# The shift of each layer norm as per partition products on GpSimd instead of one instruction on VectorE

## The chip, the cores and the metric

The kernel runs on 8 cores of one Trainium2 chip. Each core does its own 16 of 128 graphs and the cores exchange nothing. The metric is the device time in microseconds of the slowest core, from one launch. Five engines of a core matter here: TensorE (PE; its weight loads are PEld), VectorE (DVE), ScalarE (ACT), GpSimd (POOL) and the queue of SyncE that issues DMAs. Each engine works through its own instructions in their written order and waits on semaphores of the others.

## The reference, cut to what matters

`x` is 128 graphs of 128 nodes with 256 features, `adj` a 128 x 128 matrix for each graph. Four layers follow one another, each behind a layer norm and a relu, each added to `x`:

```python
h = jnp.maximum(_layernorm(x, axis=-1), 0.0)          # (x - m) / sqrt(v + eps)
x = x + _L0_gnn_ref(h, adj, ...)   # relu of T(T h W2 + h W1) + h W0 + b, T = rows of adj * exp(leaky(s_i + s_j)), normalised
h = jnp.maximum(_layernorm(x, axis=-1), 0.0)
x = x + _L1_gnn_ref(h, adj, W)     # relu of [h, mean over adj of h] W
h = jnp.maximum(_layernorm(x, axis=-1), 0.0)
x = x + _L2_gnn_ref(h, adj, k, b)  # relu of D (adj + I) D h K + b, D = 1/sqrt(row sum)
h = jnp.maximum(_layernorm(x, axis=-1), 0.0)
x = x + _L3_gnn_ref(h, adj, w, a)  # attention with tanh, then A h w
```

## The kernel before

A core's 16 graphs are 8 pairs (p = 0 to 7, G = 2 graphs each); the 128 nodes lie in the 128 partitions. The four layers are called 0, 2, 3 and 4 in the names, and the pairs run through them staggered: while pair 7 is still in layer 0, pair 2 is in layer 3. What each engine does when is written out by hand: for each engine a table (`PE_ORDER`, `ACT_ORDER`, `DVE_ORDER`, `POOL_ORDER`) gives for every step and pair a place in that engine's queue, and `in_order` sorts it. A tuple in a table means that the two graphs of the pair are done apart.

The layer norm of layer s and pair p is a chain over three engines:

- `stats` and `aggr` on VectorE (L629, L635): mean and variance of each node, for each graph, into `moments`.
- `vare` on VectorE (L640): variance plus eps, both graphs in one instruction, 128x2.
- `rstd` on GpSimd (L391): that to the power of -1/2, 128x2, both graphs at once.
- for layer 3 also `gscale` on GpSimd (L398): `gcn_scale`, which is rstd times `dh`, the root of the degree.
- `shift` on VectorE (L645): minus mean times rstd (layer 3: times `gcn_scale`), both graphs at once; it waits for GpSimd.
- `normalise` on ScalarE (L469): h is the relu of scale times x plus shift, one instruction of 128x256 for each graph. It waits for the shift alone.

What else the prediction names: `trans` on GpSimd (L404) scales the attention matrix of layer 0 by `rrow` (VectorE, L668), which follows `att` (VectorE, L661); TensorE turns `trans` in the step `trT` (L822). `gt` on GpSimd (L435) adds the two parts of `adj_gcn_t`, which the step `agg3` on TensorE (L828) multiplies with h of layer 3. `al4` on GpSimd (L442) makes `alpha_t` for `agg4` (L828). `wlo` on GpSimd (L386) splits weights. `gpre` on VectorE (L710) empties the PSUM bank of the step `wgcn`, which the step `turn2` of pair 7 (L817) then takes. `x1`, `x2`, `x3` on VectorE (L676) add a layer's result to x. `score4` on VectorE (L720) makes s4 of layer 4, which the step `s4row` on TensorE (L822) spreads over a row; then follow tanh, Prelu and exp on ScalarE, `al4`, `agg4`, a hi/lo split of its result (L558, L700), the products with the last weights, and `y` (L743), which is stored.

Each wait stands in the code as `wait(engine, name, count)`, ahead of the step's first instruction.

Of the kernel before, what the change touches and what calls it, by code (L numbers as in the profile page):

```python
# [7 lines left out]
ALU = mybir.AluOpType  # L8
# [5 lines left out]
G = 2  # L14
# [81 lines left out]
    "wlo_d": [14, 19, 20],  # L96
    "ulo": [15],
# [19 lines left out]
    "gpre": [133, 150, 153, 155, 195, 230, 236, 241],  # L117
# [52 lines left out]
def in_order(timetable):  # L170

    found = []
    for step, places in timetable.items():
        for p, at in enumerate(places):
            if isinstance(at, tuple):
                found += [(at[b], step, p, b, b + 1) for b in range(G)]
            else:
                found.append((at, step, p, 0, G))
    return [unit[1:] for unit in sorted(found)]


def graph_layers(nc, x, adj, w, wv_t, w_att_t, small, bk, b_gcn, out):
# [9 lines left out]
    with ExitStack() as ctx:  # L192
        def sb(name, shape, dt=F32):
            return ctx.enter_context(nc.sbuf_tensor(name, shape, dt))
# [38 lines left out]
        stats = sb("stats", [P, 5, pairs, G, 6])  # L233
        moments = sb("moments", [P, 5, pairs, G, 2])
        var_eps = sb("var_eps", [P, 5, pairs, G])
        rstd = sb("rstd", [P, 5, pairs, G])
        shift = sb("shift", [P, 5, pairs, G])
        gcn_scale = sb("gcn_scale", [P, pairs, G])
# [76 lines left out]
        def wait(engine, name, count):  # L315

            if count > 0:
                engine.wait_ge(done[name], count)  # L318
# [7 lines left out]
        def _(sp):  # L326
# [11 lines left out]
            def load_small(*_):  # L338
                sp.dma_start(small_sb[:, :], small).then_inc(done["small_in"], 16)

            def load_wv(*_):
                sp.dma_start(wv_t_sb[:, :, :], wv_t).then_inc(done["wv_in"], 16)

            def load_bias(*_):
                wait(sp, "bias_zero", 1)
                sp.dma_start(bias_f32[0:2 * n_bk, :], bk).then_inc(done["bias_in"], 16)
# [20 lines left out]
        def _(pool):  # L367
# [21 lines left out]
            def inv_std(s, p, lo, hi):  # L389
                wait(pool, f"var_eps{s}", G * p + hi)  # L390
                pool.tensor_tensor(rstd[:, s, p, lo:hi], var_eps[:, s, p, lo:hi], minus_half[:, 0:hi - lo], ALU.pow)\  # L391
                    .then_inc(done[f"rstd{s}"], hi - lo)

            def gscale(p, lo, hi):

                wait(pool, "rstd3", G * p + hi)
                wait(pool, "dh", G * p + hi)
                pool.tensor_tensor(gcn_scale[:, p, lo:hi], rstd[:, 3, p, lo:hi], dh[:, p, lo:hi], ALU.mult)\  # L398
                    .then_inc(done["gcn_scale"], hi - lo)

            def trans_(p, lo, hi):
                wait(pool, "rrow0", G * p + hi)
                wait(pool, "trans_t_ps", G * (p - RING) + hi)
                pool.tensor_tensor(trans[:, p % RING, lo:hi, :], alpha0[:, p % RING, lo:hi, :], per_row(rrow0[:, p, lo:hi]),  # L404
                                   ALU.mult).then_inc(done["trans"], hi - lo)
# [39 lines left out]
            def sc4(p, lo, hi):  # L445
                wait(pool, "rrow4", G * p + hi)
                pool.tensor_tensor(scale4[:, p, lo:hi], rrow4[:, p, lo:hi], deg[:, p, lo:hi], ALU.mult).then_inc(done["scale4"], hi - lo)  # L447

            steps = {"wlo": wlo, "gscale": gscale, "trans": trans_, "deg1": deg1, "dh": dh_, "am": am,
                     "self": selfm, "resc": resc, "gt": gt, "al4": al4, "sc4": sc4}  # L450
            for step, p, lo, hi in in_order(POOL_ORDER):
                if step.startswith("rstd"):
                    inv_std(int(step[-1]), p, lo, hi)
                elif step == "wlo":
                    wlo(p + DVE_SPLITS)
                else:
                    steps[step](p, lo, hi)
# [136 lines left out]
        def _(dve):  # L594
# [45 lines left out]
                dve.tensor_scalar(var_eps[:, s, p, lo:hi], moments[:, s, p, lo:hi, 1], LN_EPS, None, ALU.add)\  # L640
                    .then_inc(done[f"var_eps{s}"], hi - lo)

            def shift_(s, p, lo, hi):
                wait(dve, "gcn_scale" if s == 3 else f"rstd{s}", G * p + hi)
                dve.scalar_tensor_tensor(out=shift[:, s, p, lo:hi], in0=moments[:, s, p, lo:hi, 0], scalar=-1.0,  # L645
                                         in1=(gcn_scale if s == 3 else rstd[:, s])[:, p, lo:hi], op0=ALU.mult,
                                         op1=ALU.mult).then_inc(done[f"shift{s}"], hi - lo)

            def h0lo(p, lo, hi):
                wait(dve, "h0t_hi", G * p + hi)  # L650
                wait(dve, "hw2_ps", G * (p - RING) + hi)
                wait(dve, "hw10_ps", G * (p - RING) + hi)
                dve.tensor_tensor(h0t_lo[:, p % RING, :, lo:hi, :], by_chunk("turn0", p, lo, hi), h0t_hi[:, p % RING, :, lo:hi, :].bitcast(F32),
                                  ALU.subtract).then_inc(done["h0t_lo"], hi - lo)
# [82 lines left out]
            def y_(p, lo, hi):  # L737
# [3 lines left out]
                for b in range(lo, hi):  # L741
# [8 lines left out]
                     **{f"x{s}": lambda p, lo, hi, s=s: residual(s, p, lo, hi) for s in (1, 2, 3)},  # L750
                     **{f"a{s}lo": lambda p, lo, hi, s=s: agg_lo_sub(s, p, lo, hi) for s in (3, 4)},
                     **{f"{name}{s}": lambda p, lo, hi, s=s, part=part: part(s, p, lo, hi) for s in LAYERS
                        for name, part in (("stats", stats_), ("aggr", aggr), ("vare", vare), ("shift", shift_))}}
            for step, p, lo, hi in in_order(DVE_ORDER):
                steps[step](p, lo, hi)

# [260 lines left out]
```

## Time and profile before

| | us |
|---|---|
| median of 3 runs | 159.77 (159.71 to 160.3) |
| the profiled execution, its own time | 160.19 |
| its span on the slowest core (core 2) | 158.4 |
| PE busy | 147.6 (93%) |
| DVE busy | 113.9 (72%) |
| ACT busy | 93.7 (59%) |
| POOL busy | 66.9 (42%) |

The busy share of each engine in 40 slices of the span shows PE at 9 tenths or more in slices 2 to 24; the DVE row is at 9 in most slices near the end of the span. A busy PE counts pipelined matmuls whose ends are modelled, so waits within a row of matmuls can hide in it. In a timeline a row gives start, duration, engine, line, operation and operands; "xN" is N instructions merged, and the bracket at the end is the idle time of that engine just before, with the work that ended it.

### The profile page before, as it was taken

The numbers are of one execution on the slowest core, as the hardware profiler recorded it, in microseconds if no ns is written. First come the engines' busy times: TensorE is split into PE (matmuls) and PEld (weight loads), VectorE is DVE, ScalarE is ACT, GpSimd is POOL, SyncE is SP. The second block draws the span as 40 slices with busy tenths as digits, with TensorE's granted clock in tenths as the row PEclk, the third lists the DMA queues.
The fourth block names the chain that finished last, engine by engine and source line by source line (L and its number), as shares of the span: only waits on it lengthen the run. The fifth ranks groups of instructions, "written<-read, shape, count | busy, mean of one in ns | idle before, by whom it ended". The sixth has DMA issues, their size and how long they took to land. (4 is left out here: it accounts for less than half of the span.)

```text
span 158.4 us, 3268 instructions; the slowest of 8 cores (157.1 to 158.4 us)
## 1 busy us (share of the span) xinstructions
PE 147.6 (93%) x908; PEld 131.4 (83%) x908; DVE 113.9 (72%) x429; ACT 93.7 (59%) x216; POOL 66.9 (42%) x131
## 2 busy tenths in 40 slices
PE   7999999999999999999999996999699999949992
PEld 7989889888898888878999985878588998939891
DVE  0347556685994286167576998779789999999793
ACT  3157576496786472476787303956755758367820
POOL 3210060055794864931922506854504271624230
PEclk9999999999999999999999999999999999996998
DMA  4899994000000000000000000000000012002115
GB/s 63 178 271 228 307 240 146 2 0 0 4 2 2 0 0 4 0 0 0 4 2 0 2 0 0 0 4 0 2 0 6 0 66 68 4 0 68 66 66 199
DMA packets 6253, 7.94 MB, mean 50 GB/s; under 512 B 726, under 2 KB 4188, under 8 KB 6236
## 3 DMA queue, kind: packets, MB, share of 16 engines
q1 hardware_dynamic: 6092, 7.62, 17.6%
q8 instruction: 7, 0.11, 0.3%
q10 hardware_dynamic: 144, 0.13, 0.2%
q14 instruction: 10, 0.08, 0.2%
HBM read 5.65 MB, written 2.10 MB: 49 GB/s over the span
## 5 line engine op out<-in xcount | busy, mean ns | idle before, releaser
L391 POOL TENSOR_TENSOR rstd<-var_eps,minus_half 128x2 f32<-128x2 f32 (+1 forms) x34 | 23.2, 684 | 57.2 <-DVE var_eps L640 55.9
L469 ACT ACTIVATE h_of<-xs,shift,rstd 128x256 f32<-128x256 f32 x48 | 26.1, 596 | 13.7 <-DVE shift L645 13.3
L629 DVE BATCH_NORM_STATS2 stats<-xs 128x6 f32<-128x256 f32 x64 | 23.3, 411 | 7.3 <-DMA xs<-in_x 7.3
L810 PE MATMUL banks<-wts_hi,agg_hi 128*128 128x256 f32 x64 | 19.1, 299 | 0.3 <-DVE agg_lo L700 0.3
L810 PE MATMUL banks<-wts_hi,agg_lo 128*128 128x256 f32 x64 | 18.2, 285 | 0.0
L810 PE MATMUL banks<-wts_lo,agg_hi 128*128 128x256 f32 x64 | 18.2, 284 | 0.0
L645 DVE SCALAR_TENSOR_TENSOR shift<-moments,rstd 128x2 f32<-128x2 f32 (+1 forms) x26 | 8.6, 333 | 9.1 <-POOL rstd L391 9.0
L810 PE MATMUL banks<-wts_hi,h0t_hi 128*128 128x512 f32 x32 | 13.4, 418 | 0.0
L810 PE MATMUL banks<-wts_hi,h2t_hi 128*128 128x512 f32 x32 | 13.0, 407 | 0.0
L810 PEld LDWEIGHTS banks<-wts_hi,agg_hi 128*128 128x128 f32 x64 | 12.3, 192 | 0.8 <-issue 0.5
L558 ACT CAST agg_hi<-banks 128x512 fp32r<-128x512 f32 (+1 forms) x17 | 9.3, 557 | 6.3 <-issue 3.7
L676 DVE SCALAR_TENSOR_TENSOR xs<-banks,xs 128x512 f32<-128x512 f32 x16 | 10.7, 684 | 3.0 <-issue 2.4
L810 PE MATMUL banks<-wts_hi,h2t_lo 128*128 128x512 f32 x32 | 12.6, 395 | 0.0
L810 PE MATMUL banks<-wts_hi,h0t_lo 128*128 128x512 f32 x32 | 12.6, 395 | 0.0
L810 PE MATMUL banks<-wts_lo,h2t_hi 128*128 128x512 f32 x32 | 12.6, 394 | 0.0
L810 PE MATMUL banks<-wts_lo,h0t_hi 128*128 128x512 f32 x32 | 12.6, 393 | 0.0
L404 POOL TENSOR_TENSOR trans<-alpha,rrow 128x256 f32<-128x256 f32 x8 | 5.3, 670 | 17.1 <-issue 8.2
L553 ACT COPY hw_agg<-banks 128x512 f32<-128x512 f32 x8 | 4.7, 587 | 13.2 <-PE banks L810 10.2
L810 PEld LDWEIGHTS banks<-wts_lo,agg_hi 128*128 128x128 f32 x64 | 12.4, 193 | 0.0
L810 PEld LDWEIGHTS banks<-wts_hi,agg_lo 128*128 128x128 f32 x64 | 12.2, 191 | 0.0
L817 PE MATMUL banks<-ident,h_of 128*128 128x128 f32 x64 | 9.9, 280 | 2.1 <-DVE gcn_sum L710 1.7
L700 DVE TENSOR_TENSOR agg_lo<-banks,agg_hi 128x512 fp32r<-128x512 f32 (+1 forms) x17 | 10.7, 646 | 0.5 <-ACT agg_hi L558 0.5
(106 smaller groups left out, 400.0 us busy)
## 6 DMA issues: line engine op xcount, KB each, us to landing
xs<-in_x SPq DMA_DIRECT2D x7, 256.0 KB, 7.1
wts<-in_w SPq DMA_DIRECT2D x7, 256.0 KB, 8.0
out<-xs SPq DMA_DIRECT2D x7, 256.0 KB, 2.1
adj_sb<-in_adj SPq DMA_DIRECT2D x8, 128.0 KB, 7.1
xs<-in_x SPq DMA_DIRECT2D x2, 128.0 KB, 3.0
wv_t_sb<-in_wv_t SPq DMA_DIRECT2D x1, 256.0 KB, 7.1
w_att_t_sb<-in_w_att_t SPq DMA_DIRECT2D x1, 256.0 KB, 7.2
gcn_bias_row<-in_b_gcn SPq DMA_DIRECT2D x1, 128.0 KB, 6.8
```

What stands on the lines that cost most here:

```text
L391: pool.tensor_tensor(rstd[:, s, p, lo:hi], var_eps[:, s, p, lo:hi], minus_half[:, 0:hi - lo], ALU.pow)\
L404: pool.tensor_tensor(trans[:, p % RING, lo:hi, :], alpha0[:, p % RING, lo:hi, :], per_row(rrow0[:, p, lo:hi]), ALU.mult).then_inc(done["tr ...
L469: last = act.activation(h_of[s][:, p % RING, b, :], xs[:, p, b, :], ACT.Relu, bias=shift[:, s, p, b:b + 1], scale=scale[:, p, b:b + 1])
L553: act.copy(hw_agg[:, p % RING, lo:hi, :], of_graphs("wL1", p, lo, hi, 0, feat)).then_inc(done["hw_agg"], hi - lo)
L558: act.copy(agg_hi[:, s - 3, p % RING, :, lo:hi, :], by_chunk(f"agg{s}", p, lo, hi)).then_inc(done[f"agg{s}_hi"], hi - lo)
L629: last = dve.bn_stats(stats[:, s, p, b, :], xs[:, p, b, :])
L645: dve.scalar_tensor_tensor(out=shift[:, s, p, lo:hi], in0=moments[:, s, p, lo:hi, 0], scalar=-1.0, in1=(gcn_scale if s == 3 else rstd[:, s ...
L676: dve.scalar_tensor_tensor(out=xs[:, p, lo:hi, :], in0=change, scalar=0.0, in1=xs[:, p, lo:hi, :], op0=ALU.max, op1=ALU.add).then_inc(done ...
L700: dve.tensor_tensor(agg_lo[:, s - 3, p % RING, :, lo:hi, :], by_chunk(f"agg{s}", p, lo, hi), agg_hi[:, s - 3, p % RING, :, lo:hi, :].bitca ...
L810: last = pe.matmul(dst, left[:, c, b, :], right(c), start=(first and c == 0 and i == 0), stop=(closes and c == chunks - 1 and i == 2), ski ...
L817: last = pe.transpose(by_chunk(step, p, b, b + 1)[:, c, 0, :], h_of[s][:, p % RING, b, c * P:(c + 1) * P], ident[:, :])
```

## The change

The shift moves from VectorE to GpSimd. `shift_` and its four rows in `DVE_ORDER` are gone. GpSimd's `inv_std` calls a new `move` right behind the power (for layer 3 it is `gscale` that calls it, behind `gcn_scale`), which waits for its own engine's result and then issues one `tensor_scalar` for each graph, 128x1: mean times rstd (a scalar for each partition) times -1. `POOL_ORDER` is unchanged; the two products are part of the step ahead of them.

```diff
@@ DVE_ORDER @@
-    "shift0": [(5, 8), 11, 30, 33, 51, 62, 99, 121],
-    "shift2": [74, 75, 94, 96, 128, 167, 189, 193],
-    "shift3": [113, 114, 134, 135, 173, 209, 226, 228],
-    "shift4": [147, 169, 176, 199, 217, 243, 248, (257, 262)],
@@ gpsimd @@
                 pool.tensor_tensor(rstd[:, s, p, lo:hi], var_eps[:, s, p, lo:hi], minus_half[:, 0:hi - lo], ALU.pow)\
                     .then_inc(done[f"rstd{s}"], hi - lo)
+                if s != 3:
+                    move(s, p, lo, hi)
+
+            def move(s, p, lo, hi):
+
+                scale, name = (gcn_scale, "gcn_scale") if s == 3 else (rstd[:, s], f"rstd{s}")
+                wait(pool, name, G * p + hi)
+                for b in range(lo, hi):
+                    last = pool.tensor_scalar(shift[:, s, p, b:b + 1], moments[:, s, p, b, 0:1], scale[:, p, b:b + 1],
+                                              -1.0, ALU.mult, ALU.mult)
+                last.then_inc(done[f"shift{s}"], hi - lo)
@@ gscale @@
                     .then_inc(done["gcn_scale"], hi - lo)
+                move(3, p, lo, hi)
@@ vector @@
-            def shift_(s, p, lo, hi):
-                wait(dve, "gcn_scale" if s == 3 else f"rstd{s}", G * p + hi)
-                dve.scalar_tensor_tensor(out=shift[:, s, p, lo:hi], in0=moments[:, s, p, lo:hi, 0], scalar=-1.0,
-                                         in1=(gcn_scale if s == 3 else rstd[:, s])[:, p, lo:hi], op0=ALU.mult,
-                                         op1=ALU.mult).then_inc(done[f"shift{s}"], hi - lo)
```

On VectorE, between the two `agg_lo` of layer 3 (pairs 2 and 3) and the attention of pair 7 (`alpha0`, with its row sums `row0`), before:

```order
L700 TENSOR_TENSOR agg_lo<-banks,agg_hi 128x512 [waits res3_ps,agg3_hi] x2
L645 SCALAR_TENSOR_TENSOR shift<-moments,rstd 128x2 [waits rstd4]
L661 ISA alpha0,row0<-e0,adj_sb 128x128 [waits e0,adj_landed7,trans]
L661 ISA row0 128x1
L661 ISA alpha0,row0<-e0,adj_sb 128x128
L661 ISA row0 128x1
L689 RECIPROCAL rdeg<-deg_max 128x2 [waits deg_max]
```

and after, in the same place:

```order
L702 TENSOR_TENSOR agg_lo<-banks,agg_hi 128x512 [waits res3_ps,agg3_hi] x2
L663 ISA alpha0,row0<-e0,adj_sb 128x128 [waits e0,adj_landed7,trans]
L663 ISA row0 128x1
L663 ISA alpha0,row0<-e0,adj_sb 128x128
L663 ISA row0 128x1
L691 RECIPROCAL rdeg<-deg_max 128x2 [waits deg_max]
```

The instruction that waited there for GpSimd's `rstd4` is gone, and nothing took its place on this engine.

On GpSimd, ahead of the `adj_gcn_t` of pair 6, near the end of the program, before:

```order
L391 TENSOR_TENSOR rstd<-var_eps,minus_half 128x2 [waits var_eps3]
L398 TENSOR_TENSOR gcn_scale<-rstd,dh 128x2 [waits dh,rstd3]
L391 TENSOR_TENSOR rstd<-var_eps,minus_half 128x2 [waits var_eps3]
L398 TENSOR_TENSOR gcn_scale<-rstd,dh 128x2 [waits dh,rstd3]
L435 TENSOR_TENSOR adj_gcn_t<-adj_mean_t,self_mean 128x256 [waits adj_mean_t,self_mean]
```

and after:

```order
L387 TENSOR_TENSOR rstd<-var_eps,minus_half 128x2 [waits var_eps3]
L405 TENSOR_TENSOR gcn_scale<-rstd,dh 128x2 [waits dh,rstd3]
L397 TENSOR_SCALAR shift<-moments,gcn_scale 128x1 [waits gcn_scale]
L397 TENSOR_SCALAR shift<-moments,gcn_scale 128x1
L387 TENSOR_TENSOR rstd<-var_eps,minus_half 128x2 [waits var_eps3]
L405 TENSOR_TENSOR gcn_scale<-rstd,dh 128x2 [waits dh,rstd3]
L397 TENSOR_SCALAR shift<-moments,gcn_scale 128x1 [waits gcn_scale]
L397 TENSOR_SCALAR shift<-moments,gcn_scale 128x1
L443 TENSOR_TENSOR adj_gcn_t<-adj_mean_t,self_mean 128x256 [waits adj_mean_t,self_mean]
```

Two waits and four products now stand ahead of `adj_gcn_t` of pair 6, which TensorE takes next in its own layer 3.

## Rows read from the trace of the kernel before

**Rows 1.** Span and mean granted clock of two cores: the slowest and the fastest.
```profile
core 2: 158.4 us, clock 0.986
core 4: 157.1 us, clock 1.000
```

**Rows 2.** Who TensorE waited for (line, releaser: us in total, times, longest).
```profile
PE banks L822 <- DVE s L720: 2.1, 2, 1.9
PE banks L817 <- DVE gcn_sum L710: 1.7, 1, 1.7
PE banks L822 <- POOL trans L404: 1.4, 1, 1.4
```

**Rows 3.** Stretch, length, busy us of PE, PEld, DVE, ACT, POOL; clock; DMA share; GB/s.
```profile
13.00:96.00 83.00, 82.51 (x498) 72.46 (x496) 56.34 (x210) 51.04 (x119) 37.46 (x69) 1.00 0.15 41
```

**Rows 4.** Page, costliest groups, the shift: busy us, mean ns | idle before it, releaser.
```profile
L645 DVE SCALAR_TENSOR_TENSOR shift<-moments,rstd 128x2 f32<-128x2 f32 (+1 forms) x26 | 8.6, 333 | 9.1 <-POOL rstd L391 9.0
```

**Rows 5.** Timeline of TensorE, first instruction behind each stall or change of step.
```profile
23.02 0.38 PE L822 MATMUL banks<-ident,trans 128*128 128x128 f32 x2
...
68.12 0.38 PE L822 MATMUL banks<-ident,trans 128*128 128x128 f32 x2
...
97.58 0.41 PE L822 MATMUL banks<-ident,trans 128*128 128x128 f32 x2 [1.45 <-POOL trans L404]
...
115.05 0.66 PE L817 MATMUL banks<-ident,h_of 128*128 128x128 f32 x4 [1.68 <-DVE gcn_sum L710]
...
130.34 2.32 PE L828 MATMUL banks<-adj_gcn_t,h_of 128*128 128x128 f32 x16
...
141.79 0.40 PE L822 MATMUL banks<-ident,s 128*128 128x128 f32 x2 [1.85 <-DVE s L720]
```

**Rows 6.** Timeline of VectorE, shifts and what stands behind them.
```profile
9.45 0.14 DVE L645 SCALAR_TENSOR_TENSOR shift<-moments,rstd 128x1 f32<-128x1 f32 x1
...
68.71 0.16 DVE L645 SCALAR_TENSOR_TENSOR shift<-moments,gcn_scale 128x2 f32<-128x2 f32 x1 [4.55 <-POOL gcn_scale L398]
...
87.63 0.49 DVE L645 SCALAR_TENSOR_TENSOR shift<-moments,rstd 128x2 f32<-128x2 f32 x1 [0.22 <-POOL rstd L391]
...
88.26 1.37 DVE L661 CUSTOM_DVE_ANT_0 alpha<-e,adj_sb 128x128 f32<-128x128 f32 x1
...
94.11 0.68 DVE L676 SCALAR_TENSOR_TENSOR xs<-banks,xs 128x512 f32<-128x512 f32 x1
...
96.21 0.16 DVE L668 RECIPROCAL rrow<-row 128x2 f32<-128x2 f32 x1
...
112.68 0.16 DVE L645 SCALAR_TENSOR_TENSOR shift<-moments,rstd 128x2 f32<-128x2 f32 x1 [0.94 <-POOL rstd L391]
...
140.69 0.16 DVE L645 SCALAR_TENSOR_TENSOR shift<-moments,rstd 128x2 f32<-128x2 f32 x1 [0.32 <-POOL rstd L391]
```

**Rows 7.** Timeline of GpSimd.
```profile
22.03 0.61 POOL L404 TENSOR_TENSOR trans<-alpha,rrow 128x256 f32<-128x256 f32 x1
...
64.09 0.49 POOL L429 TENSOR_TENSOR gcn_rescale<-dh,deg_max 128x2 f32<-128x2 f32 x3
...
67.19 0.61 POOL L404 TENSOR_TENSOR trans<-alpha,rrow 128x256 f32<-128x256 f32 x1
...
88.07 1.42 POOL L386 TENSOR_TENSOR wts_lo<-wts,wts_hi 128x512 fp32r<-128x512 f32 x1
...
96.50 0.93 POOL L404 TENSOR_TENSOR trans<-alpha,rrow 128x256 f32<-128x256 f32 x1 [7.02 <-DVE var_eps L640]
...
127.38 0.69 POOL L391 TENSOR_TENSOR rstd<-var_eps,minus_half 128x2 f32<-128x2 f32 x1 [2.59 <-DVE var_eps L640]
128.21 0.20 POOL L398 TENSOR_TENSOR gcn_scale<-rstd,dh 128x2 f32<-128x2 f32 x1
...
129.51 0.73 POOL L435 TENSOR_TENSOR adj_gcn_t<-adj_mean_t,self_mean 128x256 f32<-128x256 f32 x1
```

**Rows 8.** GpSimd by line and shape: the 128x1 power (busy us, mean ns).
```profile
L391 POOL TENSOR_TENSOR rstd<-var_eps,minus_half 128x1 f32<-128x1 f32 x4 | 2.2, 556 | 4.8 <-DVE var_eps L640 4.8
```

More of the change, by code:

```diff
@@ L752, in _ @@
                      **{f"{name}{s}": lambda p, lo, hi, s=s, part=part: part(s, p, lo, hi) for s in LAYERS
-                        for name, part in (("stats", stats_), ("aggr", aggr), ("vare", vare), ("shift", shift_))}}
+                        for name, part in (("stats", stats_), ("aggr", aggr), ("vare", vare))}}
             for step, p, lo, hi in in_order(DVE_ORDER):
```

## The prediction, on record before the changed kernel ran

> **What bounds the kernel now.** I read the clock and span of the cores first. The slowest core has 158.4 us at clock 0.986, the fastest 157.1 us at 1.000 [rows 1], so all cores are alike and up to 1.3 us hang on a short dip of TensorE's clock near the end. Next the waits of TensorE: three lines [rows 2]. To the reader they say that TensorE stops for only about 5 us in the middle and the end, once each for `trans`, for `gcn_sum` and for s4. The stretch from 13 to 96 us says the rest: TensorE is busy 82.5 of 83 us at full clock while VectorE has 27 us free [rows 3]. Nothing that VectorE saves there can shorten the run; something that GpSimd delays there can lengthen it. Last the timeline of TensorE, which gives the three stalls their places: 1.45 us before 97.58, 1.68 before 115.05, 1.85 before 141.79 [rows 5]. All three end with work that comes out of VectorE's queue. So the question is what stands in that queue ahead of them, and what GpSimd has to do in its turn.
>
> **What is removed.** VectorE loses 34 shifts and the waits in them: the 26 of layers 0, 2 and 4 were busy for 8.6 us and waited 9.1 us [rows 4], and one of the 8 of layer 3 waited 4.55 us alone [rows 6]. What it is worth is worked out at the three stalls.
>
> Stall at 97.58: TensorE waits for `trans` of pair 7, which starts at 96.50 right behind `rrow` at 96.21 [rows 6, 7]. Go back in VectorE's queue. The shift at 87.63 waited 0.22 us and took 0.49 us; the second attention product behind it started at 88.26 and took 1.37 us, since GpSimd's weight split ran from 88.07 to 89.49 [rows 6, 7]. Without the shift, attention starts at 87.63 - 0.22 = 87.41. Its first product took about 0.2 us (from the shift's end at 88.12, less some overlap, to 88.26), so I let both be through by 88.0, before the split, which itself starts almost 0.5 us later than now. VectorE is then 1.6 us ahead. From there its work is tied to TensorE's wgcn and agg2 of pairs 2 to 4, and the last tie is the addition at 94.11, whose input, by my count of TensorE's matmuls, is there at about 92.5; from it to `rrow` are 2.10 us, as before [rows 6]. So `rrow` comes at 94.65, `trans` (0.93 us again, from 94.93) ends at 95.86, and TensorE, ready at 97.58 - 1.45 - 0.16 = 95.97 (0.16 us is how far the modelled end of its last matmul reaches over the next), doesn't stop. **-1.6 us.**
>
> Stall at 115.05: TensorE waits for the bank that `gcn_sum` empties. Ahead of it in VectorE's queue stands the shift at 112.68, which waited 0.94 us and took 0.16 [rows 6], and between 98 and 112 stand four more, 1.3 us at the mean of 0.33 [rows 4]. That is 2.4 us, more than the stall, and what feeds this queue is TensorE, which is 1.6 us ahead. What is late next is h of layer 2, pair 7: its shift now comes from GpSimd, and by my count ScalarE is still busy with pair 6 when it is there. **-1.8 us** (1.68 and the same overlap).
>
> Stall at 141.79: s4 of pair 5 comes out of a full VectorE queue. The shift at 140.69 waited 0.32 and took 0.16 us [rows 6]; another 0.1 us stands before it. **-0.55 us**, and all behind it is a chain (s4 row, tanh, exp, alpha, aggregate) that moves with it.
>
> At the start of the run the shift of graph 1 stands behind two `stats` that wait for a DMA, and comes at 9.45 [rows 6]. It will be there near 7.3. But the next thing TensorE needs is h of pair 1, which hangs on that same DMA; I expect 0.35 us, which the next paragraph takes back.
>
> **What is added.** 64 products of 128x1 on GpSimd, a form the trace doesn't show. Three 128x2 products in a row take 0.49 us there, so one each 0.15 us [rows 7]; the 128x1 power, 0.56 us, is the dearest small thing [rows 8]. Below 0.15 I see no reason to go, since a product reads, multiplies and writes as those do. I take 0.15, the row nearest in kind, and 0.15 to 0.55 as the bounds. The wait for the engine's own power costs a further 0.18 us: gcn_scale starts 0.14 us after rstd's end (127.38 + 0.69 = 128.07, then 128.21 [rows 7]), where an instruction that needn't wait starts 0.04 before. Each pair so holds GpSimd 0.18 + 2 x 0.15 = 0.48 us longer, 34 times about 15 us in all on an engine 42% busy. The shift is there 0.48 us after the power, against 0.28 when VectorE stood ready; where it didn't, earlier than now.
>
> Where GpSimd's queue is tight, this lands on TensorE. (a) `trans` of pair 0 starts at 22.03, for TensorE's 23.02 [rows 5, 7]; two powers with products stand ahead, one of them gets its input sooner, and it comes about 0.4 us later. That eats the 0.35 us of the start: **0**. (b) `trans` of pair 5, 67.19 to 67.80, for 68.12 [rows 5, 7]: one pair of products ahead, 0.3 us late. Behind it the shift that now holds VectorE for 4.55 us and delays the additions TensorE wants next is gone, which gives that back; but h of layer 3, pair 1, has three pairs of products ahead of its shift (1.1 us, most of it slack). **+0.2 us.** (c) `adj_gcn_t` of pair 6 runs from 129.51 to 130.24, and TensorE starts on it at 130.34 [rows 5, 7]: no slack at all. Its chain begins with the rstd at 127.38, which is tied to TensorE's own last agg2, and between them now stand two waits and four products, 2 x 0.48. **+0.9 us.** This is the new wait that I expect to see.
>
> Sum: -1.6 - 1.8 - 0.55 + 0.2 + 0.9 = -2.85 us, on the profiled execution 160.19 - 2.85 = 157.3; the median of the runs lies 0.42 us lower, so 159.77 - 2.85 = **156.9 us**.
>
> GpSimd's instruction hides, or is held up by, VectorE's in places: the attention product above lasted until GpSimd's split was over, and `trans` at 96.50 took 0.93 us beside a VectorE addition, 0.61 without one [rows 6, 7]. The Trainium skill's SBUF — State Buffer (Who interferes with whom) calls this an exclusive lock on a shared port pair; the trace agrees.
>
> **The rivals.**
> A, the products are dear. Count their number ahead of each tight place: 4 at (a), 6 at (b), 4 at (c), 4 on the way to h2 of pair 7 and `alpha_t` of pair 1. 18 in all, so each 0.1 us above 0.15 costs up to 1.8 us, and the gain of 2.85 is gone at 0.31 us for one. At 0.35 us the run takes 156.9 + 3.6 = 160.5, at 0.55 us 164. Against it: everything of GpSimd's that is narrow and not a power takes 0.15. For it: the form isn't in the trace.
> B, nothing comes of it. VectorE's saved time returns as time in which it and GpSimd hold each other up, and the two stalls stay in good part because another input (h of pair 7, `alpha_t`) is late. The 34 fewer VectorE instructions with two inputs are replaced by 64 on GpSimd; if each holds up an instruction of 128x256 once for its 0.15 us and a third of that falls on the path between 88 and 142 us (some 32 products), the loss is 1.6 us; with half of the second stall kept, 159.4. The Trainium skill's Perfetto Trace Analysis (Optimizing Scalar/DVE Operations) says that moving work between these two might not help, as they share a port.
> C, the clock dip goes. The stall of 1.85 us shrinks, and behind it the clock stays up, as on the fastest core, 1.3 us shorter [rows 1]: 155.7.
> D, the gain is half: only the first of the two large stalls closes: 158.5.
>
> **Chances.** My sum 0.40, C 0.12, D 0.18, B 0.14, A 0.16. Faster by over 0.5% (0.8 us, about what a measurement of this kernel can tell from no change) in the sum, C and most of D: 0.68. Within 0.5%: 0.17. Slower: 0.15, from A. The range that leaves out some 2 in 10 goes from 155.6 (C) to 160.0 (all of B and the mild end of A).
>
> **What would show it.** TensorE's waits for `trans` near 96 and for `gcn_sum` near 113 gone; a new one for `adj_gcn_t` of about 0.9 us near 127; the one for s4 some 1.3 us long. VectorE's waits on GpSimd gone, its busy time down by 9 to 12 us. GpSimd's up by 10 to 13, its 128x1 products 0.15 us apart. I am wrong if they stand 0.3 us or more apart, or if TensorE stops before 96 for more than 0.5 us in all.

## The result, and the profile after

The changed kernel is slower. Its runs have a median of 162.16 us (161.69 to 164.95) beside 160.04 us (159.71 to 160.72) of the kernel before on the same chip; the ratio of the times is 1.0117, with a 95% interval from 1.0062 to 1.0172. (The run of 164.95 us, in which one core took 163.2 us, counts as slow and is left out of the ratio.) The prediction said 156.9 us, with a range from 155.6 to 160.0.

The profiled run took 161.87 us, its slowest core 160.0. First the lines of the page, for the products (L397), for ScalarE's normalisation that waits for them (L477), and the engines' busy time.

```profile
PE 146.9 (92%) x908; PEld 129.4 (81%) x908; DVE 106.7 (67%) x395; ACT 93.8 (59%) x216; POOL 84.1 (53%) x195
...
L477 ACT ACTIVATE h_of<-xs,shift,rstd 128x256 f32<-128x256 f32 x48 | 26.2, 597 | 9.6 <-POOL shift L397 9.3
...
L397 POOL TENSOR_SCALAR shift<-moments,rstd 128x1 f32<-128x1 f32 x48 | 13.0, 285 | 2.6
```

VectorE lost 7.2 us of work (from 113.9 in the kernel before), less than the 9 to 12 predicted; GpSimd took on 17.2 (from 66.9) instead of 10 to 13. The products, by their line (shortest, median and longest in ns, first and last start):

```profile
L397 POOL TENSOR_SCALAR shift<-moments,rstd x48: 259/265/815, 6.5 to 146.7; 128x1 f32<-128x1 f32 x48
L397 POOL TENSOR_SCALAR shift<-moments,gcn_scale x16: 264/266/766, 64.0 to 130.6; 128x1 f32<-128x1 f32 x16
```

One alone lasts 0.265 us, two in a row 0.50, so they start 0.23 us apart. The prediction had taken 0.15. Next, whom TensorE waited for, to be held against [rows 2]:

```profile
PE banks L824 <- DVE s L722: 1.5, 2, 1.2
PE banks L830 <- POOL adj_gcn_t L443: 1.4, 1, 1.4
PE banks L772 <- POOL minus_half L365: 1.0, 1, 1.0
PE banks L824 <- POOL trans L412: 1.0, 2, 0.7
PE banks L830 <- DVE xs L745: 1.0, 1, 1.0
PE banks L819 <- ACT h_of L477: 0.8, 2, 0.6
PE banks L830 <- ACT h_of L477: 0.5, 1, 0.5
```

The wait for `gcn_sum` has gone, the one for `trans` is shorter and in two places. New are `adj_gcn_t` (expected, but 1.4 instead of 0.9 us) and two for h; one for xs has grown to 1.0 us (the one for `minus_half`, at the start, was there before). Their places on TensorE's timeline, as in [rows 5]:

```profile
72.14 0.35 PE L830 MATMUL banks<-adj_gcn_t,h_of 128*128 128x128 f32 x1 [0.53 <-ACT h_of L477]
...
98.03 0.30 PE L824 MATMUL banks<-ident,trans 128*128 128x128 f32 x1 [0.71 <-POOL trans L412]
...
114.23 0.41 PE L819 MATMUL banks<-ident,h_of 128*128 128x128 f32 x2 [0.22 <-ACT h_of L477]
...
131.61 0.35 PE L830 MATMUL banks<-adj_gcn_t,h_of 128*128 128x128 f32 x1 [1.43 <-POOL adj_gcn_t L443]
...
142.29 0.29 PE L824 MATMUL banks<-ident,s 128*128 128x128 f32 x1 [1.25 <-DVE s L722]
```

And TensorE's granted clock in 40 slices of the span, before (core 2), then after (core 6; 9 stands for 90% or more):

```profile
PEclk9999999999999999999999999999999999996998
...
PEclk9999999999999999999999999999999999999998
```

**The account.** TensorE's instructions come in the same order in every kernel here, so its timeline can be cut at the same instructions in each: I took the time between such marks on each of the 8 cores and then the median over the cores. The marks are named by their time on core 2 before; "to 152" ends at the first matmul of the last layer's closing product, the tail runs from there to the core's end. Except where the clock dips, the cores agree within 0.05 us in nearly all of these stages and within 0.2 in the one to 59.9, so far smaller differences count than in the times of whole runs. Core 4 before has a row of its own, since its clock alone stays up [rows 1].

```
from      0     13.1   59.9   81.5   97.6  115.1  130.3  148.3   sum,     tail
to       13.1   59.9   81.5   97.6  115.1  130.3  148.3  152.2   13-152
before  12.65  46.76  21.58  16.13  17.47  15.29  17.97   3.89   139.11   6.28
core 4  12.64  46.79  21.59  16.12  17.48  15.29  17.18   3.75   138.20   6.24
after   12.60  47.36  22.19  15.40  16.21  17.37  17.06   3.89   139.51   7.29
```

The change takes 0.73 and 1.26 us where the two large stalls stood, and 0.91 behind 130. It gives 0.60, 0.61 and 2.08 back in the three stages that had no large stall: +0.4 in all. Of the 0.91, 0.79 is the clock: before, seven cores fall from full clock for a while near 143 us (on core 2 the granted clock averages 0.77 from 141 to 148.3 us: part of the stretch at 1.2, part at 2.4 GHz), and after the change none does ahead of the last 3 us. Beside core 4, whose clock stayed up before too, the change gains 0.12 us behind 130 and loses 1.3 in all stages. Why the dip is gone, no run shows. A further 1.0 us is in the tail, where no shift is made. The +0.4 and the tail account for 1.4 of the 1.9 us of the ratio; where the rest lies was not traced.

### The profile page after: what moved, and what is told of

It reads as the page before. It is cut to its first block and busy times, and to the rows that moved or that the text cites. A ratio compares the mean times of both kernels' runs of the same rounds, so it can differ in the third digit from the quotient of the medians.

```text
span 160.0 us, 3268 instructions; the slowest of 8 cores (158.2 to 160.0 us)
## 1 busy us (share of the span) xinstructions
PE 146.9 (92%) x908; PEld 129.4 (81%) x908; DVE 106.7 (67%) x395; ACT 93.8 (59%) x216; POOL 84.1 (53%) x195
## 5 line engine op out<-in xcount | busy, mean ns | idle before, releaser
L387 POOL TENSOR_TENSOR rstd<-var_eps,minus_half 128x2 f32<-128x2 f32 (+1 forms) x34 | 23.8, 699 | 42.2 <-DVE var_eps L648 42.2
L477 ACT ACTIVATE h_of<-xs,shift,rstd 128x256 f32<-128x256 f32 x48 | 26.2, 597 | 9.6 <-POOL shift L397 9.3
L397 POOL TENSOR_SCALAR shift<-moments,rstd 128x1 f32<-128x1 f32 x48 | 13.0, 285 | 2.6
L655 DVE TENSOR_TENSOR h0t_lo<-banks,h0t_hi 128x512 fp32r<-128x512 f32 (+1 forms) x9 | 5.6, 631 | 8.5 <-ACT h0t_hi L510 8.4
```

The costliest lines, as they stand in the source:

```text
L397: last = pool.tensor_scalar(shift[:, s, p, b:b + 1], moments[:, s, p, b, 0:1], scale[:, p, b:b + 1], -1.0, ALU.mult, ALU.mult)
L477: last = act.activation(h_of[s][:, p % RING, b, :], xs[:, p, b, :], ACT.Relu, bias=shift[:, s, p, b:b + 1], scale=scale[:, p, b:b + 1])
```

## Experiments

The theories: **Q**, GpSimd's queue (the wait and the products delay all that stands behind them); **L**, VectorE and GpSimd hold each other up; **F**, the tail hangs on the length of VectorE's program. R is that only the start differs. Each time is beside the kernel before on the same chip, whose median was 160.2 to 161.5 us.

### The halves of the change

```diff
+ON_POOL = [...]            # which (layer, pair) has its shift on GpSimd
             def shift_(s, p, lo, hi):
+                if by_pool(s, p):
+                    return
```

All but layer 3 on GpSimd:

> The changed kernel with the 8 shifts of layer 3 given back to VectorE; the other 26 stay on GpSimd. Theory Q (GpSimd's queue: each pair of products and the wait ahead of it delays what stands behind it): one of the two product pairs ahead of adj_gcn_t of pair 6 goes, so TensorE's wait for it (1.4 us in the changed kernel) falls to 0.8, and the wait of 0.5 us for h of layer 3, pair 1, goes; but VectorE's 4.55 us wait on GpSimd near 68 is back. 161.1 us. Theory L (VectorE and GpSimd hold each other up, and that took the gain of the first stall): nothing of it hangs on layer 3, 162.0 us. Theory R (it is the start and its DMA that differ): 162.2 us.

Layer 3 alone:

> The other half of the change alone: only the 8 shifts of layer 3 go to GpSimd, 26 stay on VectorE. Theory Q: wait for adj_gcn_t of pair 6 of 0.3 to 0.7 us instead of none, h of layer 3, pair 1, 0.3 us late, and both large stalls of the kernel before stay at 1.4 to 1.7 us: 160.8 us. Theory L: the three stalls as before, 160.0 us. If the change's halves add up, this run's difference to before and that of the run without layer 3 sum to the change's +1.9 us.

Measured: without layer 3, 161.59 us, ratio 1.0017 [0.9968, 1.0065]; layer 3 alone, 164.22 us, ratio 1.0208 [1.0153, 1.0262]. The halves don't add up: 26 shifts on GpSimd cost nothing, 8 alone cost more than all 34. Without layer 3 the stages take 138.46 us and the clock has no dip either; the wait for `adj_gcn_t`, for which 0.8 us was expected, is gone. Layer 3 alone takes 2.4 us more than before from 13 to 152 by the median. Part of that is the clock, which falls near 115 or 145 us on seven cores (granted 0.92 from 115 to 132 us on core 5). On core 3 it stays up, and there the stages take 140.31 us, 2.1 more than core 4 before: 0.26 to 115, 1.8 from there to 130. It has the products' delay for `adj_gcn_t`, and VectorE still waits for the powers. TensorE on its core 3:

```profile
PE banks L849 <- DVE s L747: 2.1, 2, 1.8
PE banks L844 <- DVE gcn_sum L737: 2.0, 1, 2.0
PE banks L849 <- POOL trans L428: 1.7, 2, 1.4
PE banks L855 <- POOL adj_gcn_t L459: 1.6, 1, 1.6
```

All stalls of [rows 2] are there, with the new one on top. This went further than Q had it (160.8), and speaks against L, which expected nothing of layer 3; with a ratio of 1.0017 for the other half, R falls too. Of the 3.3 us in the ratio, what goes beyond the 2.1 of core 3 is in part the clock and in part not traced.

### GpSimd's order

```diff
-    "gt": [42, 44, 52, 62, 75, 83, 100, 103],
+    "gt": [42, 44, 52, 62, 75, 83, 95.2, 95.4],
```

> The changed kernel, with adj_gcn_t of pairs 6 and 7 moved in GpSimd's order ahead of the power of layer 3, pair 6, and its products; nothing else moves. Theory Q: TensorE's wait for adj_gcn_t of pair 6 (1.4 us) goes, that of pair 7 doesn't appear, h of layer 3, pair 6, comes up to 1.5 us later, which ScalarE mostly has in hand: 160.9 us. If the work behind 131 us is bound by VectorE's queue anyway, the stall for s4 grows by what is gained and the time stays at 161.8. Theory L: 161.8 as well, with the wait for adj_gcn_t still there because GpSimd is held up by VectorE and not by its own products.

Measured: 162.35 us, 1.0087 [1.0044, 1.0131]. The wait for `adj_gcn_t` is gone, and the stage to 130 is 1.1 us shorter than in the changed kernel; the next one is 0.56 longer, since h of pair 6 is late instead (0.44 us of a wait for it). By its ratio the run lies between Q's 160.9 us and the 161.8 expected if VectorE's queue is the bound. The wait came from GpSimd's own order, but reordering moves half of the delay instead of removing it.

### One product, no sign

```diff
-                for b in range(lo, hi):
-                    last = pool.tensor_scalar(shift[..., b:b + 1], moments[..., b, 0:1], scale[..., b:b + 1],
-                                              -1.0, ALU.mult, ALU.mult)
+                pool.tensor_tensor(shift[:, s, p, lo:hi], moments[:, s, p, lo:hi, 0], scale[:, p, lo:hi],
+                                   ALU.mult).then_inc(done[f"shift{s}"], hi - lo)
```

> The changed kernel, with one product of 128x2 for both graphs of a pair in place of two 128x1 with a scalar per partition, and without the factor -1 (that part of the computation is left out). It should be done 0.2 us after its start instead of 0.50, so each pair frees GpSimd 0.3 us earlier. Theory Q: with 1 pair ahead of trans of pair 0, 3 ahead of h of layer 3, pair 1, 2 ahead of adj_gcn_t of pair 6, 2 on the way through the last layers, about 8 x 0.25 = 2.0 us at most, I expect 1.3: 160.8 us, and the waits for adj_gcn_t 0.8 and h of layer 3, pair 1, gone. Theory W (the wait for GpSimd's own power costs more than the products): 161.7 us. Theory L: 161.9 us, since the large VectorE instructions that are held up stay where they are.

Measured: 159.16 us, 0.9863 [0.9795, 0.9931]. From 13 to 152 us it takes 135.05 us, 4.5 less than the changed kernel, twice or more what each theory allowed. The direction is Q's; the size says that each pair's 0.3 us counts some 15 times over, not 8.

### The weight split later

```diff
-    "wlo": [17, 21, 39, 71],
+    "wlo": [17, 21, 39, 72.5],
```

In the changed kernel both attention products did escape the split, as predicted: the first, at 88.48, took 0.28 us and the second 0.29, instead of the 1.37 of [rows 6]. But the next large addition ran into it. VectorE, then GpSimd, in the changed kernel:

```profile
88.48 0.28 DVE L663 CUSTOM_DVE_ANT_0 alpha<-e,adj_sb 128x128 f32<-128x128 f32 x1
...
89.94 1.79 DVE L678 SCALAR_TENSOR_TENSOR xs<-gcn_sum,xs 128x512 f32<-128x512 f32 x1
...
96.67 0.15 DVE L670 RECIPROCAL rrow<-row 128x2 f32<-128x2 f32 x1
```

```profile
89.88 1.30 POOL L382 TENSOR_TENSOR wts_lo<-wts,wts_hi 128x512 fp32r<-128x512 f32 x1
```

> The changed kernel, with GpSimd's weight split (wts_lo, the 1.30 us at 89.88) moved behind trans of pair 7, so that nothing of GpSimd's stands beside VectorE's addition at 89.94, which took 1.79 us. Theory L (the split held that addition up and ate half of the first stall's gain): the addition takes 0.7 us, trans of pair 7 starts up to 1.0 us earlier, TensorE's wait of 0.71 us for it goes, and its time from 81 to 97.6 us falls from 15.85 to 15.1; the run 161.4 us. Theory Q (GpSimd's own queue sets trans of pair 7): wait and stage stay as they are; 162.1 us. If the split itself is then needed at once, a new wait for wts_lo appears behind 98 and gives the gain back.

Measured: 162.93 us, 1.0156 [1.0103, 1.0208]. On its core 4 the addition is free:

```profile
89.71 0.69 DVE L678 SCALAR_TENSOR_TENSOR xs<-gcn_sum,xs 128x512 f32<-128x512 f32 x1
...
95.61 0.16 DVE L670 RECIPROCAL rrow<-row 128x2 f32<-128x2 f32 x1
```

```profile
103.50 0.48 PE L908 MATMUL banks<-inner,trans_t 128*128 128x256 f32 x1 [0.92 <-ACT inner L547]
```

L is right about the place: the addition took 1.1 us more beside the split, and without that `rrow` starts 5.90 us behind the addition's start instead of 6.73; the stage to 97.6 falls by about as much, from 15.40 to 14.59. The Trainium skill's SBUF — State Buffer (Who interferes with whom) calls what VectorE and GpSimd do to each other at the port pair they share an exclusive lock: 1.79 against 0.69 us agrees. L is wrong about the run: the next stage takes 17.34 instead of 16.21, with a wait of 0.92 us for ScalarE's `inner`. The split now runs on GpSimd from 96.80 to 98.08, ahead of the power whose shift ScalarE waits 1.44 us for (0.30 in the changed kernel), and that h stands ahead of `inner`.

### A filler ahead of VectorE's program

The tail first. The two last additions of VectorE, before (core 2) and after (core 6), then the changed kernel's DMA from 155 us on (a queue's packets, MB and share; issues with KB and us to landing):

```profile
155.07 0.87 DVE L743 SCALAR_TENSOR_TENSOR xs<-banks,scale,xs 128x256 f32<-128x256 f32 x2
```

```profile
155.43 0.46 DVE L745 SCALAR_TENSOR_TENSOR xs<-banks,scale,xs 128x256 f32<-128x256 f32 x1
156.19 0.48 DVE L745 SCALAR_TENSOR_TENSOR xs<-banks,scale,xs 128x256 f32<-128x256 f32 x1 [0.29 <-issue]
```

```profile
q14 instruction: 2, 0.02, 1.3%
...
out<-xs ACTq DMA_DIRECT2D x1, 128.0 KB, 2.7
```

Before, the same transfer landed in 2.0 us, and the last packet of `q14 instruction` came near 144 us. After, all 8 cores show the gap of 0.27 to 0.29 us ahead of the last addition, and a landing in 2.5 to 2.9 us.

```diff
+            for i in range(34):
+                dve.memset(unused[:, i:i + 1], 0.0)
             for step, p, lo, hi in in_order(DVE_ORDER):
```

> The changed kernel with 34 memsets of one column ahead of VectorE's first instruction, in the 5 us in which it waits for its first input: VectorE's program has as many instructions again as before the change. Theory F (VectorE's shorter program puts the loading of its next piece of code beside the last addition and the output's transfer: 0.3 us of idle time ahead of the last addition, output landing in 2.5 to 2.9 us instead of 2.0 to 2.1, on all 8 cores): both go, the code's last packet comes some 10 us earlier as in the kernel before, and the time from TensorE's last stage to the end falls by 1.0 us; 161.1 us, with all stages before 148 us as they are. Theory Q alone: nothing in the tail hangs on the length of a program; 162.1 us.

Measured: 161.5 us, 1.0071 [1.0046, 1.0096]. Every stage behind 60 us is that of the changed kernel within 0.12 us; the tail is 6.50 instead of 7.29, where the expectation had 1.0 us less. On core 3:

```profile
154.39 0.87 DVE L746 SCALAR_TENSOR_TENSOR xs<-banks,scale,xs 128x256 f32<-128x256 f32 x2
```

```profile
q14 instruction: 1, 0.01, 0.2%
...
out<-xs ACTq DMA_DIRECT2D x1, 128.0 KB, 2.1
```

The gap is in all five kernels whose VectorE program is 34 instructions shorter and has no filler, and in none of the others: their tails are 7.00 to 7.50 us, the others' 6.26 to 6.63. That the length of VectorE's program makes the tail is shown, and worth 0.8 us. That it does so by loading code there is the likely reading of the packets, not shown apart: in the changed kernel the packet in question starts at 157.4 us on core 6, beside the output's transfer but 0.7 us behind the end of the addition that was late.

### The negative mean made by VectorE

```diff
+                dve.tensor_scalar(minus_mean[:, s, p, lo:hi], moments[:, s, p, lo:hi, 0], -1.0, None, ALU.mult)
                 dve.tensor_scalar(var_eps[:, s, p, lo:hi], ...
...
-                for b in range(lo, hi):
-                    last = pool.tensor_scalar(shift[..., b:b + 1], moments[..., b, 0:1], ...
+                pool.tensor_tensor(shift[:, s, p, lo:hi], minus_mean[:, s, p, lo:hi], scale[:, p, lo:hi],
+                                   ALU.mult).then_inc(done[f"shift{s}"], hi - lo)
```

> The changed kernel with VectorE writing the negative mean (one tensor_scalar of 128x2 per pair, beside var_eps, with no wait on GpSimd) and GpSimd multiplying it by the power in one product of 128x2, in place of two of 128x1. The whole computation is done. Theory Q: the stages are those of the run with one product and no sign (mean of cores 155.4), plus up to 0.5 us for 34 x 0.1 us more of VectorE near its full stretch behind 130. Theory F: VectorE's program is as long as before the change, so the slow tail of 1.0 us is gone as well. Both: 157.5 us; Q without F: 158.8 us. If the products' shape didn't matter: 161.5 us.

Measured: 157.1 us (156.48 to 158.28), 0.98 [0.9758, 0.9842]: 2% faster than the kernel before, with the whole computation done. 134.92 us from 13 to 152, as without the sign, and a tail of 6.63: Q and F together. VectorE's 34 further instructions of 0.18 us, none of which waits for GpSimd, cost at most 0.14 us in any stage beside the run without the sign.

### No shift at all

```diff
-                act.wait_ge(done[f"shift{s}"], G * p + hi)
+                act.wait_ge(done["gcn_scale" if s == 3 else f"rstd{s}"], G * p + hi)
...
-                                          bias=shift[:, s, p, b:b + 1], scale=...)
+                                          bias=minus_half[:, 0:1], scale=...)
```

> The changed kernel with no shift made anywhere: ScalarE takes a constant column for it and waits for the power (for gcn_scale in layer 3) alone. The mean's part of the layer norm is left out. This bounds what any engine's shift costs. Theory Q: GpSimd is rid of 0.6 us a pair; all waits of TensorE for adj_gcn_t, gcn_sum and trans go, from 13 to 155 us the stages take 3.5 us less than in the kernel before and 4 to 5 less than in the changed kernel; with the tail of theory F still there 157.5 us. If contention of the two engines were the cause (theory L), the stages from 60 to 131 would still be longer than the other theory allows, and the run over 159 us.

Measured: 155.23 us, 0.9683 [0.9635, 0.9731]; 132.97 us from 13 to 152. So the shift as VectorE made it costs 6.1 us there (5.2 beside core 4, without the clock's dip), the change's 6.5, and the negative mean with one product 2.0. I had expected 3.5 us for the first: what the change removes is worth more than my terms for it, and so is what it adds. L, which had this run over 159 us, is wrong as the main cause; that the two engines also hold each other up in places is shown above.

### The products beside VectorE's shift

> The kernel before, with all 34 shifts on VectorE as they were, and the change's wait and products on GpSimd added beside them, written to a tile that nobody reads: what is added, without what is removed. From the run with no shift, which takes 5.7 us less than before in the stages, and the changed kernel, which takes 0.4 more, theory Q says that the added half costs some 6 us where VectorE's half is gone; here VectorE and ScalarE wait for the same late powers in addition: 163 to 167 us, with TensorE waiting for adj_gcn_t of pair 6 and for trans. If the products cost only what the prediction gave them (1.1 us), 161.5 us.

Measured: 164.89 us, 1.029 [1.0238, 1.0342]; 142.54 us from 13 to 152, 3.4 more than before; the cores whose clock stays up take 142.34, 4.1 more than core 4 before. The time lies in Q's range. The added half alone costs three to four times the 1.1 us that the prediction gave it.

### Two narrow products of two tensors

```diff
-                pool.tensor_tensor(shift[:, s, p, lo:hi], minus_mean[:, s, p, lo:hi], scale[:, p, lo:hi],
-                                   ALU.mult).then_inc(done[f"shift{s}"], hi - lo)
+                for b in range(lo, hi):
+                    last = pool.tensor_tensor(shift[..., b:b + 1], minus_mean[..., b:b + 1], scale[..., b:b + 1], ALU.mult)
```

> The kernel with VectorE's negative mean, and GpSimd's product of 128x2 split in two plain products of 128x1 of two tensors: the number of products of the change, at the plain product's price. The prediction gave one product 0.15 us, the pair with its wait 0.48; the changed kernel shows 0.23 apart and 0.60 a pair, the one product of 128x2 0.30 a pair. If the price of one narrow product is a matter of its form (two tensors against tensor and scalar), the pair takes 0.15 us more than one product and the run, at the 4.2 us that the stages gained for 0.30 us a pair, comes to 159.2 us: the prediction's price would have given about the time of the kernel before. If plain 128x1 products are 0.23 apart too, 161 us.

Measured: 158.72 us, 0.9893 [0.9855, 0.9931]; 136.30 us from 13 to 152. Q's 159.2 was near. Its products by their line:

```profile
L398 POOL TENSOR_TENSOR shift<-minus_mean,rstd x48: 183/190/450, 6.2 to 143.0; 128x1 f32<-128x1 f32 x48
```

A product of two tensors lasts 0.19 us where one of tensor and scalar lasts 0.265, at the same 128x1. The form sets the price, and the row with which the prediction priced it (three `gcn_rescale`, two tensors each [rows 7]) was of the other form.

### Both together

The fastest form with the later weight split:

> The fastest kernel so far (negative mean by VectorE, one product by GpSimd, 157.1 us) with the weight split moved behind trans of pair 7. VectorE's addition at 87.49, which takes 1.49 us beside the split, should take 0.7. In the changed kernel this gained 0.80 us in one stage and lost 1.1 in the next, since GpSimd's powers behind it came later. GpSimd is 0.3 us a pair shorter here: if its queue is now slack enough, 156.4 us; if the next stage takes it back again, 157.1 to 157.4 us. I expect the latter.

Measured: 157.44 us, 0.9826 [0.9791, 0.986]. The stage to 97.6 falls by 0.57 us, the next rises by 1.04, as in the changed kernel: nothing to be had there.

## Why the prediction was wrong

**The step that failed is what is added on GpSimd: the price of the product, and the number of places where it counts.** The price was 0.15 us, taken from another form of instruction; it measures 0.23 apart. By the prediction's own count (18 products ahead of tight places, 1.8 us for each 0.1) that alone gives 156.9 + 1.4 = 158.3 us, inside the range. The tail (below) and above all the count make the rest, and here is how the count shows. How long a pair holds GpSimd is read at the power near 87 us, from its end to the start of the instruction behind the products. With the change (core 6, 88.72 to 89.31: 0.59 us), with two narrow products of two tensors (core 7, 86.80 to 87.21: 0.41), and with the negative mean and one product (core 0, 86.26 to 86.55: 0.29):

```profile
88.02 0.70 POOL L387 TENSOR_TENSOR rstd<-var_eps,minus_half 128x2 f32<-128x2 f32 x1
88.82 0.52 POOL L397 TENSOR_SCALAR shift<-moments,rstd 128x1 f32<-128x1 f32 x2
89.31 0.61 POOL L425 TENSOR_TENSOR adj_mean<-adj_sb,rdeg 128x256 f32<-128x256 f32 x1
```

```profile
86.11 0.69 POOL L388 TENSOR_TENSOR rstd<-var_eps,minus_half 128x2 f32<-128x2 f32 x1
86.87 0.38 POOL L398 TENSOR_TENSOR shift<-minus_mean,rstd 128x1 f32<-128x1 f32 x2
87.21 0.61 POOL L426 TENSOR_TENSOR adj_mean<-adj_sb,rdeg 128x256 f32<-128x256 f32 x1
```

```profile
85.57 0.69 POOL L388 TENSOR_TENSOR rstd<-var_eps,minus_half 128x2 f32<-128x2 f32 x1
86.41 0.19 POOL L397 TENSOR_TENSOR shift<-minus_mean,rstd 128x2 f32<-128x2 f32 x1
86.55 0.61 POOL L424 TENSOR_TENSOR adj_mean<-adj_sb,rdeg 128x256 f32<-128x256 f32 x1
```

Against that the time from 13 to 152 us, with the median over all pairs behind which GpSimd waits for nothing:

```
kernel                       held near 87 us   median pair   13 to 152 us
no shift                            -               -           132.97
one product of 128x2                0.29            0.29        134.92
two of 128x1, two tensors           0.41            0.36        136.30
the change                          0.59            0.56        139.51
before                              -               -           139.11
before, core 4                      -               -           138.20
```

From one product to the change a pair gets 0.26 to 0.30 us longer and the stages 4.6 us: each delay counts some 15 to 18 times over. Between the two runs with narrow products, which stand 0.14 and 0.23 us apart by the median, it is 3.2 us for 0.09. **Rival A** had counted 18 products, or 9 pairs, and 1.8 us for each 0.1: half of that. It had looked only at places with little slack; that the others lose theirs as pairs get longer is how I read it, not shown place by place. A is what happened, from an earlier point than its 0.31 us: on a straight line between the third and fourth row the stages are as long as those of core 4 before when products stand about 0.19 us apart (an estimate).

The third row is also the closest that a run comes to the change at the predicted price: its products stand 0.14 us apart by the median, TensorE's wait for `adj_gcn_t` is 1.1 us where 0.9 was forecast, and its tail is 6.5 us. It is 1.1% faster than before, 1.7 us; the forecast was 2.85. So the price, with the tail, turned a gain into a loss, and the sum was too hopeful by 1.1 us besides. Its stages are 2.8 us shorter than before, and that this is almost the forecast is luck. 0.9 us of it is the clock, which the prediction kept out of its sum (rival C). The other 1.9 is a difference of two terms that were both too small: with no shift at all the stages are 5.2 us shorter than on core 4 before, where the three stalls were given 3.95, and from there the products, with VectorE's negative mean, add 3.3, where 1.1 was given.

The others of its steps:

- **First stall**: right in mechanism as far as the attention product, wrong by half in size, -0.73 us in its stage instead of -1.6. TensorE still waits 0.71 us for `trans`: the split that attention escaped caught the addition behind it for 1.1 us.
- **Second stall**: gone but for 0.22 us; with it the stage to 115 fell by 1.26 us of the expected 1.8.
- **s4**: 1.25 us left, where 1.3 was expected. But the stage behind 130 gained only 0.12 us beside core 4 before, not 0.55: with the stall shorter, TensorE waits 0.97 us at 146.10 for an addition to xs, where core 4 before stops for 0.47.
- **Rival C**: its condition came true, the dip near 144 is gone, and gave 0.79 us of the 0.91 in that stage. Without it the change would have looked worse still.
- **Ahead of 81 us**: +1.2 us in two stages, where +0.2 was expected. At 72.14 TensorE waited 0.53 us for an h that I had called mostly slack. By its own condition (TensorE stopping for over 0.5 us in all before 96) the prediction was wrong already here.
- **`adj_gcn_t` of pair 6**: the named wait, 1.43 us instead of 0.9. GpSimd ahead of it:

```profile
127.15 0.70 POOL L387 TENSOR_TENSOR rstd<-var_eps,minus_half 128x2 f32<-128x2 f32 x1 [2.47 <-DVE var_eps L648]
127.98 0.20 POOL L405 TENSOR_TENSOR gcn_scale<-rstd,dh 128x2 f32<-128x2 f32 x1
128.28 0.97 POOL L397 TENSOR_SCALAR shift<-moments,gcn_scale 128x1 f32<-128x1 f32 x2
129.21 0.70 POOL L387 TENSOR_TENSOR rstd<-var_eps,minus_half 128x2 f32<-128x2 f32 x1
130.04 0.20 POOL L405 TENSOR_TENSOR gcn_scale<-rstd,dh 128x2 f32<-128x2 f32 x1
130.33 0.50 POOL L397 TENSOR_SCALAR shift<-moments,gcn_scale 128x1 f32<-128x1 f32 x2
130.79 0.72 POOL L443 TENSOR_TENSOR adj_gcn_t<-adj_mean_t,self_mean 128x256 f32<-128x256 f32 x1
```

  The second pair took its 0.50 us, the first 0.97, beside VectorE's work with two inputs. From the first power's start to that of `adj_gcn_t` are 3.64 us, where [rows 7] has 2.13: 1.5 us more on every core, where 0.96 was reckoned. The stage grew by 2.08, so some 0.6 of it lies elsewhere.
- **The tail** was in no step and in no rival: +1.0 us, of which 0.8 goes with the filler.
- **Rival B** was right that the engines hold each other up and wrong that this decides: with a cheaper product on the same engine the run is 2% faster than before. How much of the loss is held-up time was not measured apart; the mean pair of the change is 0.05 us above the median one. The Trainium skill's Perfetto Trace Analysis (Optimizing Scalar/DVE Operations) warns that moving work between these two might not help; the runs show that it can, if what is moved is short there.

The range (to 160.0) missed because it stopped at the mild end of A. The measured 0.23 us lies near the lower of the bounds for the product (0.15 to 0.55), and with half the count and no term for the tail the whole range stood too low.

## What to carry to other kernels

Price an instruction by a row of the same operation and kind of operand, not of the same size; where none is there, take the break-even price seriously, and count every place where the queue feeds a busy engine, not only those without slack. A long queue of small instructions multiplies: here 0.3 us a pair was worth 4.6 us. Before comparing two stages, look at the granted clock in both: a dip that one of them lacks can be larger than the change. Before giving up a move between engines, split it: leave on the old engine the part that waits for nobody (the sign), and move only the part that waited.

## What the runs showed that I hadn't expected

- Removing instructions from one engine made the run's tail 1.0 us longer, and putting 34 memsets of one column at the start, where the engine had nothing to do, made it 0.8 us shorter again.
- A pair of products with a scalar per partition takes 0.50 us, of two tensors 0.33 to 0.38, one product of 128x2 0.20: twice the width is cheaper than twice the count.
- TensorE's timeline, cut at the same instructions, mostly repeats within 0.05 us over cores, chips and kernels where neither the work nor the clock differs (3.89 us for the last stage in nearly every kernel), while whole runs scatter by 1 us and more.
